# Count stage of a four-layer graph network: places packed as bytes, bank values in smaller first batches

**Trace summary.** The page is one execution under the profiler, slowest core; times in us unless marked ns, Lnnn a source line. Parts: engine busy times, 40 slices in busy tenths (PEclk is TensorE's granted clock), DMA queues, the critical chain, the costliest instruction groups (busy, mean ns, idle before and its releaser), DMA issues.

```text
span 1078.7 us, 17566 instructions
## 1 busy us (share of the span) xinstructions
PE 967.2 (90%) x4706; PEld 729.0 (68%) x4707; DVE 785.7 (73%) x1441; ACT 612.7 (57%) x964; POOL 392.7 (36%) x397
## 2 busy tenths in 40 slices
PE   6676798199999999999979999999989999995997
PEld 2233576187777777777766688888857777773886
DVE  4685665199998898889863696774368888897565
ACT  2255542199988989898723132333477777773420
POOL 1241300577777777777523132134000000043060
PEclk9676799599999999999969999999999999997999
DMA  7000522888888888888542000027654322204001
GB/s 273 1 2 12 228 91 92 289 264 264 263 257 261 262 258 260 262 261 257 172 177 98 0 1 1 1 85 300 220 156 92 67 59 60 59 2 157 1 30 49
DMA packets 62579, 152.13 MB, mean 141 GB/s; under 512 B 8240, under 2 KB 25392, under 8 KB 62256
## 3 DMA queue, kind: packets, MB, share of 16 engines
q1 hardware_dynamic: 41392, 82.08, 23.5%
q0 software_dynamic: 21120, 69.22, 20.5%
HBM read 130.30 MB, written 20.97 MB: 140 GB/s over the span
## 4 chain that ended last, share of the span: by engine, by line
PE 57%; POOL 16%; DVE 9%; issue 9%; DMA 4%; ACT 3%; SPq 2%; DVEq 0%; ACTq 0%; POOLq 0%
POOL arena L517 16%; PE ps L327 7%; PE ps L328 6%; PE ps L329 6%; PE ps L1087 5%; PE ps L1108 5%; PE ps L1096 5%; PE ps L930 4%; PE ps L831 3%; PE ps L1075 3%; PE ps L945 3%; DVE arena L1315 2%; DMA arena<-in_attr_t_dram 2%; DMA queries_keys_dram<-stage 2%; PE ps L1173 1%
## 5 line engine op out<-in xcount | busy, mean ns | idle before, releaser
L517 POOL DMA_INDIRECT arena<-messages_dram,src_i x264 | 253.0, 958 | 147.5 <-issue 136.3
L1441 DVE SCALAR_TENSOR_TENSOR msg_lo<-ps,msg_hi 128x1024 fp32r<-128x1024 f32 x132 | 161.3, 1222 | 9.6 <-ACT msg_hi L683 3.1
L674 ACT ACTIVATE ps<-arena 128x1024 f32<-128x1024 f32 x132 | 135.8, 1029 | 29.0 <-DMA arena<-messages_dram,src_i 15.7
L683 ACT ACTIVATE msg_hi<-ps 128x1024 fp32r<-128x1024 f32 x132 | 134.0, 1015 | 2.8 <-PE ps L930 2.7
L930 PE MATMUL ps<-w1e_hi,attr_hi 128*128 128x512 f32 x264 | 108.7, 412 | 29.0 <-ACT ps L674 27.0
L945 PE MATMUL ps<-msg_hi,oh_edge 128*128 128x512 f32 x264 | 104.5, 396 | 2.9 <-DVE msg_lo L1441 2.0
L930 PE MATMUL ps<-w1e_hi,attr_lo 128*128 128x512 f32 x264 | 104.3, 395 | 0.0
L930 PE MATMUL ps<-w1e_lo,attr_hi 128*128 128x512 f32 x264 | 104.1, 394 | 0.0
L945 PE MATMUL ps<-msg_lo,oh_edge 128*128 128x512 f32 x264 | 103.1, 390 | 0.0
L1562 DVE CUSTOM_DVE_ANT_0 arena<-ps,arena 128x1024 f32<-128x1024 f32 x64 | 78.1, 1221 | 25.3 <-PE ps L1087 18.7
L774 ACT ACTIVATE arena<-ps 128x512 f32<-128x512 f32 x128 | 69.5, 597 | 46.4 <-PE ps L1096 46.3
(11 more groups left out here) (296 smaller groups left out, 2028.7 us busy)
## 6 DMA issues: line engine op xcount, KB each, us to landing
arena<-in_attr_t_dram SPq DMA_DIRECT2D x132, 128.0 KB, 4.0
queries_keys_dram<-stage SPq DMA_DIRECT2D x16, 512.0 KB, 3.7
k_h<-queries_keys_dram SPq DMA_DIRECT2D x16, 512.0 KB, 6.8
arena<-messages_dram,src_i POOLq DMA_INDIRECT x264, 4.0
counts_dram<-arena SPq DMA_DIRECT2D x1, 4096.0 KB, 13.1
turned_counts_dram<-arena SPq DMA_DIRECT2D x8, 512.0 KB, 2.6
arena<-counts_dram SPq DMA_DIRECT2D x1, 4096.0 KB, 16.6
q_h<-queries_keys_dram SPq DMA_DIRECT2D x16, 256.0 KB, 5.2
```

Source lines behind the costliest of these rows:

```text
L517: pool.indirect_dma_start(out=gath[:, u, j * D:(j + 1) * D], out_offset=None, in_=p_dram, in_offset=bass.IndirectOffsetOnAxis(ap=src_i[:, ...
L674: act.activation(pair(u), gath[:, u % SLOTS, :], ACT.Copy).then_inc(seeded, 1)
L683: act.activation(msg_hi[:, u % PAIRS, :], pair(u), ACT.Relu).then_inc(hi_set, 1)
L1441: dve.scalar_tensor_tensor(msg_lo[:, u % PAIRS, :], pair(u), 0.0, msg_hi[:, u % PAIRS, :].bitcast(F32), ALU.max, ALU.subtract).then_inc(lo ...
```

**Old kernel.**

- median of three runs: 1079.6 us
- profiled execution: 1080.88 us
- its span: 1078.7 us
- granted TensorE clock, mean: 0.944
- TensorE busy with matmuls: 967.2 us (90%)
- VectorE busy: 785.7 us (73%)
- ScalarE busy: 612.7 us (57%)
- ScalarE busy from 24 to 111 us: 37.60 us
- first and last start of a count matmul (L865): 30.3 and 110.1 us

**Task.**

```python
edge_index = jnp.stack([src, dst])
adj = jnp.zeros((n, n), dtype=x.dtype).at[edge_index[0], edge_index[1]].set(1.0)
...
x = _layernorm(x + _L0_gnn_ref(x, edge_index, L0_gnn_weight, L0_gnn_bias), axis=-1)
x = _layernorm(x + _L1_gnn_ref(x, edge_index, edge_attr_128, ...), axis=-1)
x = _layernorm(x + _L2_gnn_ref(x, batch0, edge_index, L2_gnn_W), axis=-1)
x = _layernorm(x + _L3_gnn_ref(x, L3_gnn_wc, L3_gnn_wn, L3_gnn_bias, edge_index), axis=-1)
```

**Modification.** Four groups' places (divided by 8, one byte each) stand packed in a 32-bit word. TensorE's sequencer loads a word at every fourth group and gets each place with a shift and a mask in registers; the load is no longer done one group ahead. VectorE writes the bytes with a copy. SyncE takes two bank values first, then eight at a time.

```diff
-        place_i = sb("place_i", [P, GROUPS], I32)
+        place_b = sb("place_b", [P, GROUPS], U8)
...
-                for g in range(0, GROUPS, GATES):
-                    needs = [sp.value_load(ready_i[0:1, n:n + 1], min_val=1, max_val=BANKS) for n in range(g, g + GATES)]
+                for g in (0, *range(2, GROUPS, GATES)):
+                    needs = [sp.value_load(ready_i[0:1, n:n + 1], min_val=1, max_val=BANKS)
+                             for n in range(g, min(g + GATES if g else 2, GROUPS))]
                     for ready in needs:
                         sp.wait_ge(count_free, ready)
                         sp.sem_inc(bank_ready, 1)
...
-            def place_of(g):
-
-                return pe.value_load(place_i[0:1, g:g + 1], min_val=0, max_val=CRING * 512 - P)
+            places = place_b[:].bitcast(I32)
...
             def count_round(r):
                 pe.wait_ge(tables_set, r + 1)
                 pe.sem_inc(spacer, 1)
-                ahead = place_of(0)
                 for g in range(GROUPS):
                     if isinstance(r, int) and g and g % EVERY == 0 and FIRST + g // EVERY - 1 < NB:
                         supports(FIRST + g // EVERY - 1)
-                    place = ahead
-                    if g + 1 < GROUPS:
-                        ahead = place_of(g + 1)
+                    if g % 4 == 0:
+                        packed = pe.value_load(places[0:1, g // 4:g // 4 + 1])
+                    shifted = packed * 8 if g % 4 == 0 else packed >> (g % 4 * 8 - 3)
+                    place = pe.snap(shifted & 0x7F8, min_val=0, max_val=CRING * 512 - P)
                     pe.wait_ge(bank_ready, r * GROUPS + (g + 1))
                     pe.wait_ge(hot_set, r * GROUPS + (g + 1))
...
-                link(dve.tensor_scalar(place_i[:], b2_f, 8.0, None, ALU.mult))
+                link(dve.tensor_copy(place_b[:], b2_f))
```

**Outcome.** The kernel now needs 1.1% less time.

The kernel took 1068.28 us (median of four runs, 1066.90 to 1070.49) against 1079.89 us before (four runs, 1079.04 to 1082.74). The medians differ by 11.6 us; the ratio that the runs give is 0.9885, 95% interval 0.9872 to 0.9899. The profiled execution's span fell from 1078.7 to 1066.4 us.

The account below looks back on a forecast made before the run. The prediction took TensorE's sequencer to bound the count stage, with VectorE next: the stage falls from 80 to some 66 us, and nearly all of that, 14 us, reaches the end, giving 1066 us, 8 in 10 between 1059 and 1072.

Parts of the forecast that it names:

- The cause: Count stage, TensorE: its sequencer spends 0.46 us of each group's 0.87; 88 groups make 76 of the stage's 80 us.
- the sequencer runs ahead there: Support blocks in the count stage: they mostly hide behind the groups' 76 us, as TensorE's sequencer runs ahead during them.
- the gaps are put down mostly to issue: Count stage, TensorE: groups start every 0.86 to 0.87 us, matmuls take 0.34 or 0.50; mostly issue ends the gap.
- The sequencer's new pace: Count stage, TensorE's sequencer after packing: 0.41 + 0.11 + 0.1, about 0.6 us a group or 54 us in all.
- The next limit: Count stage, VectorE: 88 one-hot tiles at 670 ns are 59 us, with copies and stalls some 65; stage some 66.
- The smaller first batch: Start of the count stage, SyncE's bank values: first groups start 1 to 2 us sooner, replacing TensorE's 2.28 us wait.
- What reaches the end: Stages after the count stage: they follow in a chain, so nearly all of its gain, 14 us, reaches the end.
- The way to the other side: Count stage: VectorE and bank releases already set the pace; exposed loads add some 3 us, 1083 us; chance of slower 0.04.

**Why the prediction was right, and where terms were off.**

**The cause.** In the count stage TensorE's sequencer set the pace of the groups, not its array. For every group of three matmuls it loaded a place from memory, 0.46 us of instructions, and a group came each 0.86 to 0.87 us although its matmuls took 0.34 or 0.50. Packing four places in a word cuts the loads from 88 to 22, and the stage, from the first to the last start of a count matmul, from 79.8 to 65.5 us. With packing alone the kernel took 1065.16 us beside 1080.92 before; with only the bank values' batches changed, 1080.36, within the noise. With a load for every group put back in the packed kernel, groups came at 0.77 to 0.81 us and the kernel took 1074.32. The loads of the kernel before show the pace most plainly: of the 87 steps from one load to the next 69 are 0.86 to 0.90 us, and the loads went on while a support block (a block of the first layer's `x @ weight`) held the array from 44.0 to 50.3 us, until 48.4. So the prediction was right that the sequencer runs ahead there. It was not right that the gaps are put down mostly to issue: that was 12.5 of TensorE's 28.9 us of waits. A group with a wait put down to VectorE or SyncE could still come at the same pace, as those at 54.55 and 57.17 us, 0.90 and 0.86 after the ones before. The Trainium skill, "Perfetto Trace Analysis", section Sequencer Loop, says that the sequencer pushes engine instructions into a queue and executes control instructions itself, in microcode. The trace agrees, with 297 + 146 + 18 ns of such work for each group and matmuls that waited for issue.

**The sequencer's new pace, mis-sized.** The prediction had about 0.6 us a group; a stretch of the packed kernel shows 0.51. It counted the instructions' own lengths and not the pauses between them. In the trace of the kernel before 0.64 us pass, in the median, from the start of a load to the start of the wait that follows its assertion; in the packed kernels 0.36 for a load alone, and 0.19 for the shift and the mask. The prediction had 0.05 to 0.15 for these two, which no row of the kernel before shows. With these sizes a group without a load should come after 0.87 - 0.64 + 0.19 = 0.42 us and one with a load after 0.78. They came after 0.42 to 0.44 and 0.77.

**The next limit, right in kind and partly by luck in size.** The prediction had VectorE's one-hot tiles next, for a stage of some 66 us, and it took 65.5. VectorE's tiles are the largest share of the stage's chain of waits, 36.9%, but the support blocks follow with 29.3%. The sum put 59 us on the tiles, 88 times a mean of 670 ns, and some 6 on copies and stalls. The tiles overlap: they were busy for 54.5 us before and 53.1 after. The copies took 2.7 us and VectorE waited 10.8 for TensorE. The two errors nearly cancel. A part of the gain may also lie in what no term had: the granted TensorE clock in the stage was on average 0.75 of full speed and not 0.68, and the support blocks took 20.2 us and not 23.0. No run separates these 2.8 us from the rest.

**The smaller first batch, wrong.** The prediction gave it a start 1 to 2 us sooner. Two groups did run at once, but the third then waited 3.41 us for SyncE, since the next batch loads eight values before it releases the first. From SyncE's first load to the first turning matmul (the first that transposes the finished counts, for which all banks must have been evicted) the whole change took 73.6 us and packing alone 73.7.

**What reaches the end, mis-sized.** The prediction let nearly all of the stage's 14 us reach the end; 11.6 were measured (10.9 to 13.8 by the interval). From SyncE's first load to the last count matmul's start 84.4 us became 67.7, a gain of 16.7; at the first turning matmul 14.0 of it were left. The missing 2.7 us are ScalarE's: its degree pass over 128 columns of the counts (it sums which of them are not zero), hidden before under the last groups at 0.87 us each, now ends after the last matmul, and three evictions stand behind it. With that pass joined to the last one, the turning came 3.3 us after the last count matmul's start instead of 5.9. The rest is not shown to be a property of the change: the tables were ready 0.9 us later in the profiled run after (26.6 against 25.7 us; the four packed kernels lie between 25.8 and 26.8), and from the first turning matmul to the end of the span 965.4 us before and 966.2 after lie inside the 963.5 to 966.2 that all six profiled executions show.

**The way to the other side** was that VectorE and the bank releases set the pace already, and that the load, no longer done ahead, would show. In part they did hold TensorE, before and after: its waits for VectorE went from 10.0 to 9.4 us, for SyncE from 6.4 to 6.2. But they did not keep the stage from getting shorter, and a group behind a load comes only 0.35 us later than the others, once in four groups. The 3 us that this way was priced at do not follow from its terms, as 22 times 0.46 us are 10.1.

**What to carry to other kernels.**

When an engine's gaps are put down to issue and repeat at one period, add up its sequencer's loads and register operations, with the pauses between them, against that period: values that are read one by one can be packed and shifted out. Then look at what the faster stage will end on: work of another engine that hid under its last groups, such as a degree pass ahead of the last evictions, takes part of the gain back. Making only the first batch smaller gave nothing measurable here, as a full batch was still loaded before the next release.

**What the runs showed of the hardware.**

A place loaded with bounds cost 297 + 146 + 18 ns in the sequencer, and 0.64 us with the pauses between; a load without bounds, followed by a shift and a mask, cost 301 + 36 + 36, or 0.36 and 0.19 us with the pauses. The 146 ns operation appears behind each load with bounds in the kernel before and not at all behind the packed loads, so it is no cost of loading as such; what in it takes the time was not tried. Loading one value ahead had hidden nothing of the sequencer's own time: in both kernels its next instruction started 0.36 us after the start of a load (median, for the packed kernel with a load at each group), whether the value was wanted at once or a group later. So a load put in front of its group delayed the group by 0.35 us, about its own length.
